# Double buffers in the preparation of keys and queries, and reads spread over the attention steps

**Profile.** One profiled execution on the slowest core, in us unless ns is written; L12 is line 12 of the kernel. 1 busy time (PEld: TensorE's weight loads), 2 busy tenths in 40 slices (PEclk: granted clock), 3 DMA queues, 4 the chain that ended last, 5 costly groups with the idle time before them and its releaser, 6 DMA issues. The chain is left out here.

```text
span 795.2 us, 9624 instructions
## 1 busy us (share of the span) xinstructions
PE 668.4 (84%) x3247; PEld 414.5 (52%) x3266; DVE 465.8 (59%) x777; ACT 338.7 (43%) x594; POOL 318.0 (40%) x491
## 2 busy tenths in 40 slices
PE   5846259998999987878999999997579998966886
PEld 3433124333344332744777777775266775852554
DVE  3834667887888831654834343434355556357985
ACT  2422306887788884426432222342223031102565
POOL 8523475758643450381001010010122437246897
PEclk9978556999999995989999999999699998996999
DMA  8757297578600003900020000000200000000001
GB/s 249 176 163 144 106 162 84 63 80 89 82 1 2 1 0 127 349 15 1 0 106 1 0 1 0 1 1 0 66 1 0 1 1 1 0 1 0 27 33 47
DMA packets 22952, 43.39 MB, mean 55 GB/s; under 512 B 3869, under 2 KB 10657, under 8 KB 22145
## 3 DMA queue, kind: packets, MB, share of 16 engines
q1 hardware_dynamic: 15992, 32.59, 13.2%
q0 software_dynamic: 6048, 10.03, 11.3%
q10 hardware_dynamic: 872, 0.27, 0.2%
HBM read 32.27 MB, written 10.49 MB: 54 GB/s over the span
## 5 line engine op out<-in xcount | busy, mean ns | idle before, releaser
L661 DVE TENSOR_REDUCE mx<-ps_f 128x2 f32<-128x1024 f32 x128 | 151.5, 1221 | 36.5 <-PE ps_f L599 36.1
L752 ACT ACTIVATE prob<-ps_s 128x512 f32<-128x512 f32 x256 | 134.6, 606 | 39.9 <-PE ps_s L617 39.8
L617 PE MATMUL ps_s<-q_stacks,k_stacks 53*128 53x512 f32 x256 | 92.2, 494 | 5.5 <-ACT prob L752 3.1
L599 PE MATMUL ps_f<-k_stacks,q_stacks 53*128 53x512 f32 x256 | 65.8, 463 | 20.9 <-PEq L203 16.4
L617 PEld LDWEIGHTS ps_s<-q_stacks,k_stacks 53*128 53x128 f32 x256 | 36.7, 193 | 88.5 <-ACT prob L752 68.2
L626 PE MATMUL ps_o<-prob,vst 128*32 128x512 f32 x512 | 72.3, 640 | 2.6 <-ACT prob L752 2.6
L1132 ACT ACTIVATE qs<-ps_g 128x512 f32<-128x512 f32 x40 | 24.0, 599 | 89.3 <-PE ps_u L1016 89.2
L1199 DVE SCALAR_TENSOR_TENSOR h<-ps_u,most,qs 128x512 f32<-128x512 f32 x32 | 24.0, 751 | 62.6 <-ACT qs L1132 62.6
L168 POOL TENSOR_TENSOR norm_tmp_att<-st 128x4 f32<-128x4 f32 x4 | 1.0, 240 | 142.3 <-DVE st L1238 142.3
L688 POOL TENSOR_TENSOR q_stacks<-minus,q_stacks 128x1024 fp32r<-128x1024 f32 x16 | 37.9, 2371 | 49.7 <-ACT minus L743 49.7
L599 PEld LDWEIGHTS ps_f<-k_stacks,q_stacks 53*128 53x128 f32 x256 | 31.7, 204 | 29.8 <-issue 17.2
(11 more groups left out here) (286 smaller groups left out, 1483.3 us busy)
## 6 DMA issues: line engine op xcount, KB each, us to landing
k_stacks<-room_k POOLq DMA_DIRECT2D x18, 256.0 KB, 7.5
q_stacks<-room_q POOLq DMA_DIRECT2D x18, 256.0 KB, 8.6
up<-in_up SPq DMA_DIRECT2D x10, 256.0 KB, 6.7
x<-in_x SPq DMA_DIRECT2D x4, 512.0 KB, 9.7
ctx_raw<-in_ctxTC SPq DMA_DIRECT2D x4, 512.0 KB, 7.3
room_k<-k_high SPq DMA_DIRECT2D x4, 512.0 KB, 6.6
room_k<-k_low_part SPq DMA_DIRECT2D x4, 512.0 KB, 4.5
room_q<-q_high SPq DMA_DIRECT2D x4, 512.0 KB, 2.8
```

What stands on the lines that cost most here:

```text
L599: last = pe.matmul(ps_f[n % 2][:, h, :], qs[rows(h), 2 * f + pair, qt * P:(qt + 1) * P], ks[rows(h), 2 * f + pair, :], start=True, stop=True)
L617: pe.matmul(ps_s[n % 3][:, :], ks[rows(h), 2 * s + pair, kt * P:(kt + 1) * P], qs[rows(h), 2 * s + pair, :], start=True, stop=True).then_i ...
L661: dve.tensor_reduce(mx[:, f % 2, qt, 2 * pair:2 * pair + 2], ps_f[n % 2][:, :, :], AX_X, ALU.max).then_inc(used, 1)
L752: act.activation(prob[:, kt % 2, j, :], ps_s[n % 3][:, :], ACT.Exp, scale=SCALE)\
```

**Starting point.**

| what | before |
|---|---|
| median of three runs | 799.97 us |
| profiled execution: its time / its span | 798.12 / 795.2 us |
| PE, DVE busy | 668.4 us (84%), 465.8 us (59%) |
| ACT, POOL busy | 338.7 us (43%), 318.0 us (40%) |
| preparation, to the first score matmul | 0 to 103.8 us |
| wait of ScalarE for the sum of query parts (20 to 150 us) | 41.3 us in 4 waits |

**Computes.**

```python
x = x + tanh(g_xattn[0]) * L0_xattn(layernorm(x), ctx, mask, mask, Wq, bq, Wk, bk, Wv, bv, Wp, bp)
x = x + tanh(g_ffn[0])   * L0_ffn(layernorm(x), ...)          # top-2 of 8 experts, and a shared one
x = x + tanh(g_xattn[1]) * L1_xattn(layernorm(x), ctx, ...)   # co-attention
x = x + tanh(g_ffn[1])   * L1_ffn(layernorm(x), ...)          # quantised feed-forward

def L0_xattn(target, context, ...):
    q = heads(target @ Wq.T + bq); k = heads(context @ Wk.T + bk); v = heads(context @ Wv.T + bv)
    q, k = rope(q), rope(k)                     # x * cos + rotate_half(x) * sin
    attn = softmax(where(mask, q @ k.T * D ** -0.5, -inf))
    return (merge(attn @ v) @ Wp.T + bp) * mask
```

**Patch.** Parts and low halves get two buffers each for keys and for queries, used in turn by batch, and the turned parts one each instead of one for both; the high halves keep one each. Every batch has its own semaphore of writes. ScalarE transposes the next batch before it rounds the queries of this one, and copies both landed stacks. VectorE takes the statistics of the last two batches at once. The addition, rounding, low half and writes of the last batch's queries move into the attention phase. There GpSimd's reads come in threes at other steps, some between split and lower.

```diff
@@ preparation, SyncE
             for b in range(B):
                 sp.wait_ge(high_done, 2 * b + 1)
-                stacks.write(sp, "k", b, 0, k_out)
+                stacks.write(sp, "k", b, 0)
                 sp.wait_ge(k_low, b + 1)
-                stacks.write(sp, "k", b, 1, k_out)
+                stacks.write(sp, "k", b, 1)
+                if b > 1:
+                    sp.wait_ge(q_low, b)
+                    stacks.write(sp, "q", b - 1, 1)
                 if b + 2 < B:
                     load_ctx(b + 2)
-                if b:
-                    sp.wait_ge(q_low, b)
-                    stacks.write(sp, "q", b - 1, 1, first_q_out if b == 1 else turned["q_out"])
-                sp.wait_ge(high_done, 2 * b + 2)
-                stacks.write(sp, "q", b, 0, turned["q_out"] if b else first_q_out)
+                if b == 1:
+                    sp.wait_ge(out["q"][0], 32)
+                    stacks.first_read(sp, "q")
+                if b + 1 < B:
+                    sp.wait_ge(high_done, 2 * b + 2)
+                    stacks.write(sp, "q", b, 0)
                 if b == 0:
-                    sp.wait_ge(k_out, 32)
+                    sp.wait_ge(out["k"][0], 32)
                     stacks.first_read(sp, "k")
-                if b == 1:
-                    sp.wait_ge(first_q_out, 32)
-                    stacks.first_read(sp, "q")
-            sp.wait_ge(q_low, B)
-            stacks.write(sp, "q", B - 1, 1, turned["q_out"])
-            sp.wait_ge(k_out, 32 * B)
+                    sp.wait_ge(q_low, 1)
+                    stacks.write(sp, "q", 0, 1)
@@ preparation, VectorE: turn_parts
-                if which == OF_Q:
-                    if b:
-                        dve.wait_ge(first_q_out, 32)
-                    wait(dve, out, 32 * (b - 1))
-                else:
-                    wait(dve, out, 32 * b)
-                wait(dve, summed, n)
+                if b > 1:
+                    dve.wait_ge(out[name][b - 2], 32)
+                if b:
+                    dve.wait_ge(summed, 2 * b + which - 1)
@@ preparation, ScalarE
             def high_part(b, which):
                 act.wait_ge(summed, 2 * b + which + 1)
-                act.copy(high[which][:, :, :], part[which][:, :, :]).then_inc(high_done, 1)
+                if b:
+                    act.wait_ge(out["kq"[which]][b - 1], 32)
+                act.copy(high[which][:, :, :], part[which][b % 2][:, :, :]).then_inc(high_done, 1)
...
+            transposed(0)
             for b in range(B):
-                transposed(b)
-                if b == B - 1:
-                    act.wait_ge(stacks.first_in["k"], FIRST_K)
...
                 high_part(b, OF_K)
                 if b + 1 < B:
                     normalise(b + 1)
-                high_part(b, OF_Q)
+                    transposed(b + 1)
+                if b == B - 2:
+                    land("k")
+                if b == B - 1:
+                    land("q")
+                else:
+                    high_part(b, OF_Q)
@@ preparation, GpSimd
             for b in range(B):
+                if b == 1:
+                    low_q(0)
                 add_parts(b, OF_K)
-                if b:
+                if b > 1:
                     low_q(b - 1)
+                if b < 2:
+                    ln_pool(pool, b + 1, LATER[b])
                 if b + 1 < B:
-                    ln_pool(pool, b + 1, (QT * (b + 1), QT * (b + 2)))
-                add_parts(b, OF_Q)
-            low_q(B - 1)
+                    add_parts(b, OF_Q)
...
+LATER = ((QT, 2 * QT), (2 * QT, 4 * QT))
@@ attention, SyncE
+            sp.wait_ge(turned["last_high"], 1)
+            stacks.write(sp, "q", B - 1, 0)
+            sp.wait_ge(turned["last_low"], 1)
+            stacks.write(sp, "q", B - 1, 1)
@@ attention, GpSimd
-            def stacks_ahead(s):
-
-                if s in (0, 4):
-                    stacks.fixed_keys(pool, 2 + s // 4)
-                    stacks.read_keys(pool, 2 + s // 4)
+            def stacks_between(s):
+
+                if s == 0:
+                    stacks.read(pool, "q", 1, 0, 6)
+                if s in (2, 6):
+                    stacks.read(pool, "k", 2 + s // 6, 0, 3)
+                if s in (3, 7):
+                    stacks.read(pool, "k", 2 + s // 6, 3, 6)
+                if s in (4, 8):
+                    stacks.read(pool, "q", 2 + s // 8, 0, 3)
+                if s in (5, 9):
+                    stacks.fixed_queries(pool, 2 + s // 9)
+
+            def stacks_behind(s):
                 if s in (1, 5):
-                    stacks.clear_queries(pool, 2 + s // 4)
+                    stacks.fixed_keys(pool, 2 + s // 5)
                 if s in (2, 6):
-                    stacks.read_queries(pool, 2 + s // 4)
-                    stacks.fixed_queries(pool, 2 + s // 4)
-            pool.wait_ge(turned["k_out"], 32 * B)
-            stacks.read_keys(pool, 1)
-            pool.wait_ge(turned["q_out"], 32 * (B - 1))
-            stacks.read_queries(pool, 1)
+                    stacks.clear_queries(pool, 2 + s // 6)
+                if s in (4, 8):
+                    stacks.read(pool, "q", 2 + s // 8, 3, 6)
+            add_turned(pool, turned["part"][1][1], turned["q_turn"]).then_inc(turned["last_sum"], 1)
+            stacks.read(pool, "k", 1, 0, 6)
...
+            pool.wait_ge(turned["last_high"], 1)
+            pool.tensor_tensor(turned["low"][1][1][:, :, :], turned["part"][1][1][:, :, :],
+                               turned["high"][1][:, :, :].bitcast(F32), ALU.subtract).then_inc(turned["last_low"], 1)
...
                 if s + 1 < STEPS:
                     split(s + 1)
+                    stacks_between(s)
                     lower(s + 1)
                 bias(s)
-                stacks_ahead(s)
+                stacks_behind(s)
@@ attention, ScalarE, before its first copy of maxima
+            act.wait_ge(turned["last_sum"], 1)
+            act.wait_ge(turned["out"]["q"][B - 2], 32)
+            act.copy(turned["high"][1][:, :, :], turned["part"][1][1][:, :, :]).then_inc(turned["last_high"], 1)
```

More of the change, by code:

```diff
@@ L216, in phase_prepare @@
         xnT = sb("xnT", [P, DC, S], F32)
-        turn = sb("turn", [P, DC, S], F32)
+        turn = [sb("k_turn", [P, DC, S], F32), turned["q_turn"]]
         mrow_u8 = sb("mrow_u8", [B, S], U8)
[L219 to L222, removed]
         less_mean, rstd, rstd_ready, ln_vector, ln_pool = row_statistics(nc, sb, sem, per, "A")
@@ L235, in phase_prepare @@
         parts, summed, high_done, k_low, q_low = sem("parts"), sem("summed"), sem("high_done"), sem("k_low"), sem("q_low")
-        k_out, first_q_out = turned["k_out"], sem("first_q_out")
+        out = turned["out"]
         stacks.first_in = {"k": turned["landed"][0], "q": sem("first_q_in")}
@@ L339, in turn_parts @@
             def turn_parts(b, which):
-                done, held, out = ((k_done, ps_k, k_out), (q_done, ps_q, turned["q_out"]))[which]
-                n = 2 * b + which
+                name = "kq"[which]
+                done, held = ((k_done, ps_k), (q_done, ps_q))[which]
                 dve.wait_ge(done, b + 1)
-                if which == OF_Q:
-                    if b:
-                        dve.wait_ge(first_q_out, 32)
-                    wait(dve, out, 32 * (b - 1))
-                else:
-                    wait(dve, out, 32 * b)
-                wait(dve, summed, n)
+                if b > 1:
+                    dve.wait_ge(out[name][b - 2], 32)
+                if b:
+                    dve.wait_ge(summed, 2 * b + which - 1)
                 for c in range(DC):
-                    dve.scalar_tensor_tensor(out=part[which][:, c, :], in0=held[c][:, :], scalar=bqk[:, which, c:c + 1],
-                                             in1=trig[:, 0, :], op0=ALU.add, op1=ALU.mult)
+                    dve.scalar_tensor_tensor(out=part[which][b % 2][:, c, :], in0=held[c][:, :],
+                                             scalar=bqk[:, which, c:c + 1], in1=trig[:, 0, :], op0=ALU.add, op1=ALU.mult)
                 for c in range(DC):
-                    last = dve.scalar_tensor_tensor(out=turn[:, 1 - c, :], in0=held[c][:, :],
+                    last = dve.scalar_tensor_tensor(out=turn[which][:, 1 - c, :], in0=held[c][:, :],
                                                     scalar=bqk[:, which, c:c + 1], in1=trig[:, 1, :], op0=ALU.add,
@@ L361, in low_k @@
                 dve.wait_ge(high_done, 2 * b + 1)
-                dve.tensor_tensor(low[OF_K][:, :, :], part[OF_K][:, :, :], high[OF_K][:, :, :].bitcast(F32), ALU.subtract)\
+                dve.tensor_tensor(low[OF_K][b % 2][:, :, :], part[OF_K][b % 2][:, :, :], high[OF_K][:, :, :].bitcast(F32),
+                                  ALU.subtract)\
                    .then_inc(k_low, 1)
@@ L368, in copy_values @@
                     dve.wait_ge(v_done, QT * b + 2 * (q // 2) + 2)
```

(91 more changed lines are left out.)

**After the run.** The kernel now needs 5.0% less time.

The changed kernel takes 758.76 us (median of 4 runs, 756.48 to 762.23) against 799.34 us of the kernel before beside it: a ratio of 0.9499, 95% interval 0.9449 to 0.955, 40.6 us less. The profiled execution took 762.23 us, the longest of the four; its span is 759.5 us.

The account below looks back on a forecast made before the run. The prediction took preparation to be bound by a ring of waits for query writes, with no unit full. 800 us less 32 (earlier attention), 1 (clock) and 4 (spread reads) gave 763 us, range 752 to 778.

Parts of the forecast that it names:

- preparation is a ring of waits in which no engine is full: Preparation up to 103.8 us: no unit is full; VectorE waits 9.75 and 4.08 us for query writes, other work queues behind.
- attention starts at 72 us, 32 us sooner: End of preparation: first score matmul at 72 us instead of 103.81, from 63 us plus 9 us.
- a floor: Preparation can't end before 63 us: after 20 us VectorE has about 42 us of work, the DMA engines 47 less some 4.
- allowance of 9 us: Preparation: 9 us added to 63 us because the high halves stay single and SyncE issues in order.
- the tail of the last queries hides in attention: Attention's first steps: the last queries' addition, rounding and subtraction fall where GpSimd waits for maxima anyway; no time charged.
- spreading the reads gives 4 us: Attention steps: three reads fit into the wait before lowering; twice 1.8 us for key reads, twice 0.5 for query reads.
- denser matmuls keep the clock up in preparation, 1 us: Preparation: dense matmuls should keep TensorE's clock above the 0.77 of this stretch, counted as 1 us.
- The strongest way to the other side: Batch borders: late reads and high halves stall attention, single high buffers keep preparation's old length: 806 us; slower, chance 0.02.
- The sum: Whole kernel: 800 - 32 - 1 - 4 = 763 us, later phases not touched; chance 0.95 of faster by over 0.5%.

**Why the prediction was right.**

The prediction was 763 us, within 752 to 778; the kernel took 758.76. The main cause of the gain is that the preparation lost a ring of waits through single buffers: VectorE could not form the rotated parts of a batch's queries before both halves of the batch before had been written to DRAM, and keys, transposition and next projection queued behind it. The listing shows why: a low half is computed into the memory of its part, so the part is not free until the low half has landed. With the waits of one buffer put back, and nothing else, the first score matmul came at 85.57 instead of 71.61 us and the kernel took 772.31 us. With the engines' orders of before as well it came at 95.16 us, and the kernel took 781.38 us. The first score matmul of the kernel before was at 103.81 us.

**That preparation is a ring of waits in which no engine is full.** Right. Before, VectorE stood 21.9 us in three waits ahead of query parts; the prediction names the two of 9.75 and 4.08 us, the third was 8.02 us. VectorE's busy time from 20 us to attention went from 45.6 only to 38.3 us and TensorE's from 44.8 to 39.5, yet the stretch shrank from 84 to 51.6 us. The share of time in which the DMA engines were busy rose from 0.56 to 0.82.

**That attention starts at 72 us, 32 us sooner.** Right: 71.61 us, 32.2 us sooner. It was a sum of a floor (63 us, from the work left on VectorE or the DMA engines after 20 us) and an allowance of 9 us for the single high halves and the order of writes. Of the work, 43 us was forecast for the DMA engines and 42.3 us (0.82 of 51.6 us) measured, and 42 us for VectorE, where 38.3 us came. The allowance of 9 us was worked out from no row, so that the sum came within 0.4 us is in part luck. The trace after has such waits: 7.8 us of ScalarE for landed query and key halves (5.0 and 2.8 us), and 2.5 us of TensorE for the context. No run took those away, so that they make up the 9 us is argued, not shown.

**What the 32.2 us are made of** the prediction did not divide. The runs do: the orders of before put back alone cost 7.7 us, the waits of one buffer alone 14.0, both together 23.6, so they nearly add (21.7) with 1.9 us of interplay. The waits ahead of query parts point to its source: 7.04, 4.03 and 4.03 us with the new orders, 10.07, 9.85 and 4.03 us with those of before, in which low halves are written later. The 14.0 us holds two kinds of wait that were put back together: for writes (15.1 us of VectorE) and, through one turned part for keys and queries, for GpSimd's sum (8.1 us). Of the 7.7 us of the orders ScalarE's alone is 3.8. Finishing the last batch's queries in attention gave another 6.8 us (78.43 us with it undone), namely 2.5 of addition, 1.0 of rounding, 2.3 of low half and the gaps and issues between. Together 30.4 of 32.2 us, if this last part is worth as much with the old waits and orders around it, which no run tried. The last 1.8 us is left to the copy of landed queries, 3.4 us on VectorE before and 3.7 us on ScalarE after, and to the joint statistics; neither was undone by itself, and starts of attention scattered by 1.1 us between two kernels with the same preparation.

**That the tail of the last queries hides in attention.** Right. From the first score matmul to the first lowering it took 13.0 us before, after, and with the tail put back into the preparation.

**That spreading the reads gives 4 us: twice 1.8 us for the key reads and twice 0.5 us for the query reads.** These terms add up to 4.6 us, not 4. The size is about right, one term of it wrong. With the reads put back where they were, the 15 steps took 3.6 us longer, and the first lowering came 1.5 us later after the first score matmul; the kernel took 765.24 us. But the key reads of batch 2 were worth 0.4 us, not 1.8: their step was 12.88 us long before because TensorE's granted clock was still at 0.50 until its start and 0.85 on average in it. A kernel with those reads moved and the clock at 0.86 had a step of 12.8 us all the same, and one with the reads in place and the clock at 1.00 had 11.6. The reads of batch 1's queries ahead of the first lowering, which the prediction left out, made up for it with 1.5 us.

**That denser matmuls keep the clock up in preparation, 1 us.** The clock did rise, from 0.77 to 0.94 on average, and TensorE was busy 5.3 us less for the same matmuls; how much of that reached the start of attention no run shows. TensorE was then idle for 7.3 us between its last projection and attention (16.45 us before), and attention began at 0.50 (1.2 GHz) in both traces. The Trainium skill, TensorE: Matmul & The Clock Gate, section "What's actually happening", describes a clock gate that is half closed by default and that activity opens; the trace agrees at the start of attention, 0.50 after the idle stretch. What the clock gave back in attention, which the prediction did not count, is 1.3 us in the third step (from the second lowering to the third), at 1.00 instead of 0.85. Why it rose earlier is open. The third step was at 1.00 in the changed kernel and in four others, those with the waits of one buffer, with or without the orders of before, with the last queries finished in preparation, and with the reads put back. It was at 0.86 and 0.87, and the step 12.8 us long, with two buffers and the orders of before, or ScalarE's alone. In these two TensorE had been idle for only 3.1 us and attention began at the full clock, which fell in its first step.

**The strongest way to the other side** was a stall at batch borders from late reads, and a ring through the single high halves that keeps the old length: 806 us, a price that the prediction worked out from no row. Neither came: from the second on, the lowerings after lie 11.17 to 11.20 us apart, and the high halves cost waits of 2 to 3 us each. A longer wait is possible there: with the orders of before, ScalarE stood 10.04 us before one high half, and still the kernel with two buffers was far ahead, at 79.32 us for the first score matmul against 95.16 with one buffer's waits.

**The sum.** 40.6 us came between the medians, 37 us was forecast. The traces hold 32.2 us of earlier attention and 4.7 us within it. The other 3.7 us stands in no trace; the later phases, which the change does not touch, scattered by 5 us between the traces of the changed kernel and its variants, which is room enough for it.

**What to carry to other kernels.**

When no engine and no queue is full, look for the buffer whose reuse waits for the landing of a write, and count how much stands in line behind that wait; second buffers there, with a turned part of its own for keys and for queries, were worth 14 us here, and the order in which engines handle the parts another 7.7 us. Give the floor of the new stage as the busiest engine's work, and name the waits of the buffers that stay single, since their size is the weakest term. Before a long step is put down to the reads issued in it, compare its granted clock with that of its neighbours.

**What the runs showed of the hardware.**

A write of 512 KB from SBUF to DRAM took 2.6 to 3.1 us from issue to landing for the high query halves of the kernel before, and 8.6, 7.4 and 3.5 us for the low ones of batches 0 to 2. In the kernel with two buffers and the orders of before, the low ones took 11.5, 12.1 and 3.6 us. Each of the two long writes was issued within 8 us of six reads into the landing buffer and behind key writes, the first also behind a load of the context. The list of transfers from 20 to 95 us of that kernel gives medians:

```profile
room_q<-q_high SPq DMA_DIRECT2D x4, 512.0 KB, 3.0
k_landing<-room_k SPq DMA_DIRECT2D x6, 256.0 KB
room_q<-q_low SPq DMA_DIRECT2D x3, 512.0 KB, 11.5
```

So the same transfer took up to four times as long with others in flight beside it. All of these were issued from SyncE's queue. The Trainium skill, Trainium Kernel Development and Optimization, section "Key Constraints", says that transfers from the queues of SyncE, ScalarE and GpSimd run on the same 16 engines and interleave; the long landing times here fit that for transfers of one queue, and no run compares queues. The changed kernel packs its transfers into a shorter preparation, 223 GB/s instead of 147, and there batch 0's low query half took 10.7 us to land, against 8.6 before.

TensorE's granted clock was 0.50 for the first 26 us of attention, while matmuls were busy for 9.3 of 13.0 us and then for 11.8 of 13.0 us (before, 103.8 to 129.8 us), and 0.85 on average in the third step. After the change it was 0.55 in the second step and 1.00 in the third. The rise came about 5 us sooner within attention, an estimate from these averages, and the third step was 1.3 us shorter for it.
